# A graph attention kernel: 32-row bands, a ring of four half buffers, and six of eight tiles' message rows kept

### What is the reference?

```python
proj_s = feature @ W_s.T
proj_t = feature @ W_t.T
z = proj_s[src] + proj_t[dst]
z = jnp.where(z >= 0, z, NEG_SLOPE * z)
e = (z @ W_attn.T)[:, 0]
m = jax.ops.segment_max(e, src, num_segments=n)
e_exp = jnp.exp(e - m[src])
denom = jax.ops.segment_sum(e_exp, src, num_segments=n)
alpha = e_exp / denom[src]
msg = feature[src] * alpha[:, None]
agg = jax.ops.segment_sum(msg, dst, num_segments=n)
```

### Which lines change?

The tiles of a half are dealt to four groups of 256 consecutive edges, and each group has a band of 32 rows of `proj_t` instead of the common window of 128: the one-hot is [32 rows x 256 edges] per group, four groups stacked on the partitions, and its matmul has 32 rows of contraction at a tile position of its own. The gathered rows have a ring of four half buffers in place of two. Six tiles of a half are gathered wide, stored and looked up, and two are gathered again. The tables of a half are summed one step later, and the clearing of `moe_in` moves from the score pass to the message pass. The setup finds the least destination of each group. The diff, cut to its core:

```diff
-    PAD_NODE = NP - 1
+    PAD_NODE = N if TAIL < P else NP - 1
...
-    KEEP = 4
+    KEEP = 6
+    RING = 4
+    GROUPS_W = 4
+    GROUP_ROWS = P // GROUPS_W
+    GROUP_EDGES = HALF * P // GROUPS_W
...
-                by_half = dst_f[:, 0:ET].rearrange("p (k t) -> p k t", t=HALF)
-                v.tensor_reduce(dst_range[:, 0, :], by_half, AX.X, ALU.min).then_inc(s_range, 1)
+                by_half = dst_f[:, 0:ET].rearrange("p (k j g) -> p k j g", g=GROUPS_W, j=HALF // GROUPS_W).rearrange("p k j g -> p g k j")
+                v.tensor_reduce(dst_range[:, 0, :, :], by_half, AX.X, ALU.min).then_inc(s_range, 1)
...
-        wide_w = m.take(2, KEEP, ZW + D)
-        thin_w = m.take(2, max(1, HALF - KEEP), ZW)
+        taken = [(m.take(KEEP, ZW + D), m.take(HALF - KEEP, ZW) if KEEP < HALF else None) for _ in range(RING - 1)]
+        w_idx = [m.take(HALF).bitcast(I32) for _ in range(RING)]
...
# GpSimd, score pass
                         hold(g, s_idx, k + 1, s_held)
-                        hold(g, s_kst[h], 8 * (k - h), s_held)
+                        hold(g, s_kst[r], 4 * (k - r), s_held)
                         for u in range(HALF):
                             if u % GATHERS == 0:
-                                hold(g, s_z, HALF * (k - 2) + u + GATHERS, s_held)
+                                hold(g, s_z, HALF * (k - RING) + u + GATHERS, s_held)
...
# TensorE, score pass
+                        for q in range(GROUPS_W):
+                            rows_q = slice(q * GROUP_ROWS, (q + 1) * GROUP_ROWS)
+                            wait(pe, s_sc, HALF * k + first + q - 3)
+                            pe.matmul(psum[:, Z_BANK[q], 0:ZW], hot_T[h][rows_q, j * P:(j + 1) * P], t_win[rows_q, h, :], start=True, stop=False,
+                                      tile_position=(q * GROUP_ROWS, 0))
+                        for q in range(GROUPS_W):
+                            u = first + q
                             if u % GATHERS == 0:
-                                wait(pe, s_in[h][u // GATHERS], 8 * GATHERS * (k - h) + 16 * GATHERS)
-                            wait(pe, s_sc, HALF * k + u - 3)
-                            pe.matmul(psum[:, Z_BANK[u % 4], 0:ZW], hot_T[h][:, u * P:(u + 1) * P], t_win[:, h, :], start=True, stop=False)
-                            pe.matmul(psum[:, Z_BANK[u % 4], 0:ZW], ident[:, :], source_rows(h, u, ZW), start=False, stop=True).then_inc(s_z, 1)
+                                wait(pe, s_in[r][u // GATHERS], 4 * GATHERS * (k - r) + 16 * GATHERS)
+                            pe.matmul(psum[:, Z_BANK[q], 0:ZW], ident[:, :], source_rows(r, u, ZW), start=False, stop=True).then_inc(s_z, 1)
...
-                    def step(k, h):
-                        sum_z(k + 1, 1 - h, 0, 2)
+                    def step(k, j):
+                        h = j % 2
+                        sum_z(k + 1, 1 - h, (j + 1) % RING, 0)
                         spread(k, h)
-                        sum_z(k + 1, 1 - h, 2, HALF)
-                        tables(k, h)
+                        if not (isinstance(k, int) and k == 0):
+                            tables(k - 1, 1 - h)
+                        sum_z(k + 1, 1 - h, (j + 1) % RING, 1)
...
# VectorE, score pass
-                        v.tensor_scalar(hot_T[h], dst_row[h], win_base[:, span(k, 1)], row_id[:, :], ALU.subtract, ALU.is_equal).then_inc(s_hotT, 1)
+                        v.tensor_scalar(hot_T[h], dst_row[h], group_id[:, span(k, 1)], None, ALU.is_equal).then_inc(s_hotT, 1)
...
+                        wait(v, s_ex2, k)
                         for u in range(HALF):
                             weighted_sum(k + 1, 1 - h, u)
-                            if u == 1:
+                            if u == 1 and not ending:
+                                hot(k + 2, h)
+                            if u == 4:
                                 running_max(k, h)
-                            if u == 3:
-                                if not ending:
-                                    hot(k + 2, h)
-                                if not first:
-                                    merge(k - 1, 1 - h)
-                            if u == 5:
+                            if u == 5 and not first:
+                                merge(k - 1, 1 - h)
+                            if u == 6:
                                 one_hots(k + 1, 1 - h)
                         half_top(k + 1, 1 - h)
-                        if not ending:
-                            indices(k + 3, 1 - h)
+                        if not isinstance(k, int) or k + 1 + RING < HALVES:
+                            indices(k + 1 + RING, (j + 1) % RING)
...
# SyncE, score pass
                         hold(sp, s_hotT, k - 1, s_held)
-                        sp.dma_start(dst_row[h], edge_rows[1, span(k * HALF * P, HALF * P)].partition_broadcast(P)).then_inc(s_dstr[h], 16)
+                        sp.dma_start(dst_row[h],
+                                     edge_rows[1, span(k * HALF * P, HALF * P)].rearrange("(g c) -> g c", c=GROUP_EDGES).unsqueeze(1)
+                                     .to_broadcast([GROUPS_W, GROUP_ROWS, GROUP_EDGES])).then_inc(s_dstr[h], 16)
                         hold(sp, s_z, HALF * (k - 1), s_held)
-                        base = sp.value_load(win_nodes[0:1, span(k, 1)], min_val=0, max_val=NP)
-                        sp.dma_start(t_win[:, h, :], proj_t[bass.ds(base, P), :]).then_inc(s_tw[h], 16)
+                        for q in range(GROUPS_W):
+                            base = sp.value_load(group_base[0:1, span(GROUPS_W * k + q, 1)], min_val=0, max_val=NP)
+                            sp.dma_start(t_win[q * GROUP_ROWS:(q + 1) * GROUP_ROWS, h, :], proj_t[bass.ds(base, GROUP_ROWS), :]).then_inc(s_tw[h], 16)
+
+                    def keep(k, r):
+                        for g in range((KEEP + GATHERS - 1) // GATHERS):
+                            hold(sp, s_in[r][g], 4 * GATHERS * (k - r) + 16 * GATHERS, s_held)
+                        sp.dma_start(kept_rows[span(k, 1), :, :, :].rearrange("k p u c -> p (k u) c"), taken[r][0][:, :, ZW:ZW + D]).then_inc(s_kst[r], 16)
...
-                    clear(moe_in[NT * P:NE * SLOTS, :])
...
# SyncE, message pass
-                        sp.dma_start(lo_row[h], edge_rows[2, span(k * HALF * P, KEEP * P)].partition_broadcast(P)).then_inc(s_lor[h], 16)
+                        lows_k = edge_rows[2, span(k * HALF * P, HALF * P)].rearrange("(g j c) -> j g c", j=HALF // GROUPS_W, c=P)
+                        for j in range(LOW_PARTS):
+                            n = min(GROUPS_W, KEEP - GROUPS_W * j)
+                            sp.dma_start(lo_row[h].rearrange("p (u c) -> p u c", c=P)[:, GROUPS_W * j:GROUPS_W * j + n, :],
+                                         lows_k[j, 0:n, :].partition_broadcast(P)).then_inc(s_lor[h], 16)
...
                         load_x(i - 1)
+                        clear(moe_in[span(i * P, P), :])
```

More of the change, by code:

```diff
@@ L431, in _ @@
+                dve.done(v.tensor_reduce(whole_range[0:HALVES, 1:2], extremes[0:HALVES, 1, :], AX.X, ALU.max))
+                dve.done(v.tensor_tensor(spans[0:HALVES, 0:GROUPS_W], extremes[0:HALVES, 1, :], extremes[0:HALVES, 0, :], ALU.subtract))
                 dve.then(v.tensor_tensor(bound[0:1, 2:3], bound[0:1, 2:3], bound[0:1, 3:4], ALU.add))
+                dve.done(v.tensor_tensor(spans[0:HALVES, GROUPS_W:], whole_range[0:HALVES, 1:2], whole_range[0:HALVES, 0:1], ALU.subtract))
                 dve.then(v.tensor_scalar(bound[0:1, 2:3], bound[0:1, 2:3], SCORE_BOUND * SLOPE / (1.0 - SLOPE), None, ALU.is_gt))
+                dve.then(v.tensor_scalar(spans[0:HALVES, GROUPS_W:], spans[0:HALVES, GROUPS_W:], float(GROUP_ROWS - P), None, ALU.add))
@@ L439, in _ @@
-                dve.then(v.tensor_copy(win_base[:, 0:HALVES], psum[:, 3, 0:HALVES]))
-                dve.done(v.tensor_copy(attn_col[:, :], psum[:, 3, HALVES + 1:HALVES + 1 + DC]))
-                dve.done(v.tensor_scalar(fits[:, :], psum[:, 3, HALVES:HALVES + 1], 0.5, None, ALU.is_lt))
+                dve.done(v.tensor_copy(group_base.rearrange("p (k g) -> p g k", g=GROUPS_W), bases[0:1, 0:GROUPS_W, :]))
+                for q in range(GROUPS_W):
+                    rows_q = slice(q * GROUP_ROWS, (q + 1) * GROUP_ROWS)
+                    dve.done(v.tensor_scalar(group_id[rows_q, 0:HALVES], bases[rows_q, q, :], row_in_group[rows_q, :], None, ALU.add))
@@ L598, in graph_transformer_kernel @@
         m = Arena()
-        w_idx = [m.take(HALF).bitcast(I32) for _ in range(2)]
-        wide_w = m.take(2, KEEP, ZW + D)
-        thin_w = m.take(2, max(1, HALF - KEEP), ZW)
+        taken = [(m.take(KEEP, ZW + D), m.take(HALF - KEEP, ZW) if KEEP < HALF else None) for _ in range(RING - 1)]
+        w_idx = [m.take(HALF).bitcast(I32) for _ in range(RING)]
+        attn_w = m.take(ZW)
+        m = Arena(x_all[:, :, :].rearrange("p t c -> p (t c)"), NT * D)
```

(136 more changed lines are left out.)

106 lines of the change are left out of this document (63 added, 43 removed).

### What did one profiled run look like?

How to read it: one execution, slowest core, us unless ns; L and a number is a source line. 1 busy time by engine, 2 the same in 40 slices (tenths; PEclk the granted TensorE clock), 3 DMA queues, 4 the chain that set the end, 5 groups by cost and what they waited for, 6 DMA issues and landing times. The chain is left out here.

```text
span 3505.0 us, 49628 instructions
## 1 busy us (share of the span) xinstructions
PE 2550.0 (73%) x10777; PEld 1970.0 (56%) x10777; DVE 1553.7 (44%) x6405; ACT 645.6 (18%) x2062; POOL 1481.1 (42%) x1433
## 2 busy tenths in 40 slices
PE   2966776676767676776758888888886716999960
PEld 1535665565656565655646666666664614575740
DVE  4443444344444444434437666667675510000027
ACT  2741111111111111111111111111111411212110
POOL 0015544554545545455536666666663140000026
PEclk9978888887887878888879989999999758999985
DMA  4336666665656656555546666666662112212113
GB/s 157 126 117 215 186 193 187 194 201 179 203 182 184 189 167 180 174 173 176 179 112 176 183 176 173 182 179 181 182 177 72 32 66 102 85 59 85 58 48 112
DMA packets 332663, 525.62 MB, mean 150 GB/s; under 512 B 43078, under 2 KB 245520, under 8 KB 332496
## 3 DMA queue, kind: packets, MB, share of 16 engines
q1 hardware_dynamic: 244816, 292.67, 26.0%
q0 software_dynamic: 87808, 232.50, 24.4%
HBM read 403.84 MB, written 121.18 MB: 150 GB/s over the span
## 5 line engine op out<-in xcount | busy, mean ns | idle before, releaser
L644 POOL DMA_INDIRECT pool_mem<-node_tab,pool_mem x784 | 783.3, 999 | 985.0 <-issue 548.3
L749 PE MATMUL psum<-pool_mem,x_all 128*128 128x258 f32 x1568 | 580.7, 457 | 430.1 <-DVE pool_mem L827 283.1
L827 DVE SCALAR_TENSOR_TENSOR pool_mem<-psum,pool_mem 128x258 f32<-128x258 f32 x784 | 320.0, 424 | 854.9 <-remote 546.5
L749 PEld LDWEIGHTS psum<-pool_mem,x_all 128*128 128x128 f32 x1568 | 333.0, 228 | 510.6 <-DVE pool_mem L827 290.5
L750 PE MATMUL psum<-pool_mem,ident 128*128 128x258 f32 x1568 | 549.9, 437 | 0.0
L1304 PE MATMUL psum<-pool_mem 128*128 128x256 f32 x1568 | 433.4, 437 | 107.6 <-DVE pool_mem L1433 67.4
L1143 POOL DMA_INDIRECT pool_mem<-node_tab,pool_mem x392 | 377.8, 964 | 292.3 <-issue 146.5
L1304 PEld LDWEIGHTS psum<-pool_mem 128*128 128x128 f32 x1568 | 337.7, 221 | 172.9 <-DVE pool_mem L1433 70.9
L750 PEld LDWEIGHTS psum<-pool_mem,ident 128*128 128x128 f32 x1568 | 352.6, 225 | 69.3
L1973 POOL DMA_INDIRECT pool_mem<-moe_out,slot_in x49 | 77.6, 1584 | 507.8 <-PEq L1966 493.2
L686 ACT ACTIVATE x_all<-x_all,neg_max 128x8 f32<-128x8 f32 x98 | 29.8, 304 | 1329.6 <-DVE neg_max L838 1105.6
(11 more groups left out here) (226 smaller groups left out, 2847.9 us busy)
## 6 DMA issues: line engine op xcount, KB each, us to landing
x_all<-edge_rows SPq DMA_DIRECT2D x98, 512.0 KB
kept_rows<-pool_mem SPq DMA_DIRECT2D x98, 512.0 KB
pool_mem<-kept_rows SPq DMA_DIRECT2D x98, 512.0 KB
pool_mem<-edge_rows SPq DMA_DIRECT2D x98, 256.0 KB
pool_mem<-node_tab,pool_mem POOLq DMA_INDIRECT x1176
pool_mem<-in_L_ffn_w_dram SPq DMA_DIRECT2D x16, 1024.0 KB, 7.5
node_tab<-pool_mem SPq DMA_DIRECT2D x49, 258.0 KB, 2.4
pool_mem<-proj_t SPq DMA_DIRECT2D x98, 129.0 KB
```

What stands on the lines that cost most here:

```text
L644: g.indirect_dma_start(source_rows(h, u, ZW + D), None, node_tab, bass.IndirectOffsetOnAxis(ap=w_idx[h][:, u:u + 1], axis=0)).then_inc(s_i ...
L749: pe.matmul(psum[:, Z_BANK[u % 4], 0:ZW], hot_T[h][:, u * P:(u + 1) * P], t_win[:, h, :], start=True, stop=False)
L827: v.scalar_tensor_tensor(out=dot_w[:, u % 4, :], in0=psum[:, Z_BANK[u % 4], 0:ZW], scalar=0.0, in1=attn_w, op0=ALU.max, op1=ALU.mult, accu ...
```

### What were the times without the change?

| | before |
|---|---|
| median of three runs (lowest to highest) | 3505.16 us (3497.49 to 3506.46) |
| profiled execution | 3506.85 us, span 3505.0 us |
| PE, PEld, DVE, ACT, POOL busy, share of the span | 73%, 56%, 44%, 18%, 42% |
| granted TensorE clock, mean | 0.847 |
| DMA | 525.62 MB, mean 150 GB/s |
| bytes on the gather and scatter queue (q0) | 232.50 MB, 24.4% of 16 engines |
| bytes on the other queue (q1) | 292.67 MB, 26.0% of 16 engines |

### Did it help?

The edit cost 3.3% of the run time.

The changed kernel takes 3609.98 us (median of ten runs, 3595.43 to 3634.54) against 3494.95 us for the kernel before (ten runs, 3479.47 to 3514.21). The ratio is 1.033, 95% interval 1.030 to 1.036: slower by 3.3%. Its profiled execution took 3607.84 us.

A forecast was written before the change was run, and what follows sets the result against it. The score pass was taken to be bound by GpSimd (10.1 us a half) or the transfers (9.6 us), estimated together at 11.8 us. The sum was 3505 - 382 + 64 + 8 = 3195 us, range 3060 to 3330.

The forecast's parts named there:

- 382 us less in the score pass: Score pass: four buffers take GpSimd's pauses off the path, saving 3.9 us in each of 98 halves, 382 us less.
- 64 us more in the message pass: Message pass: six looked-up tiles instead of four add an estimated 1.3 us a pair over 49 pairs, 64 us more.
- 8 us more in the setup: Setup: the finer bands add some 8 us of small VectorE steps.
- forecast 11.8: Score pass: estimated us per half, down from 15.7, as limits of 10.1 and 9.6 us do not overlap perfectly.
- another way to a loss: Queued window loads hold score halves at 15.7 us, message pass loses 2 us a pair: near 3605 us; slower given 0.04.
- Four buffers take these pauses off the path: Score pass: buffers handed back late cause GpSimd's pauses; four remove them, taking a half from 15.7 to 11.8 us.
- GpSimd's 10.1 us per half: Score pass: time GpSimd itself needs for eight gathers, 8 x (0.96 + 0.30), one of two candidates for the next limit.
- TensorE and VectorE lie below this: Score pass: neither engine was taken to limit a half, both lying below the estimated 11.8 us.
- The bytes are not the limit: Score pass: added 0.52 MB and removed 0.48 MB per half leave the transfer floor near 9.6 us, below GpSimd's 10.1.

### Why was the prediction wrong?

I had forecast 3195 us, range 3060 to 3330; 3609.98 us were measured, slower instead of faster. The sum had three terms: 382 us less in the score pass, 64 us more in the message pass, 8 us more in the setup. By the two profiles the score pass took 154.8 us more (17.1 us a half, where I had forecast 11.8), everything behind the last score 63.9 us less, and the setup 10.1 us more.

**The main cause of the measured loss is the 32-row bands.** With the bands alone undone (one window of 128 rows, its one load and full-height one-hot matmuls), and ring, order and six kept tiles left as changed, the kernel took 1.000 times the time before (0.997 to 1.003) instead of 1.033, and its score pass 1564.8 us instead of 1679.9. That is as much as the whole loss, 115 us.

The traces show where it lies. On the mean of 95 halves a half takes 17.0 us with bands and 15.8 without. The scores of the first four tiles take 5.5 against 5.6 us, the wait from the fourth to the fifth score 7.6 against 5.7 us, the last three scores 3.9 against 4.5 us. In that one wait the fifth tile's result is late: its score starts 4.8 us after the start of its identity matmul with bands and 2.5 us without.

It does not lie in the array's changes between 32-row and full-height matmuls as such. The four 32-row matmuls of a group do run side by side (eight records in 0.72 us, where the eight full-height records that follow take 2.01 us). The full-height weight load behind a group then waits 0.34 us at the high clock and 0.66 us at the low one, 1.0 us a half in all. Still, at the high clock the one-hot and identity matmuls of a half's second four tiles take 2.66 us from first to last with bands and 3.71 us without (medians of 88 and 90 halves). Only where the kinds changed at every matmul did the changes set the time: the half was 22.3 us long, at the low clock throughout. Nor does the lower clock with bands (0.70 in the score pass, against 0.85) show as lost time: it is low in the first four tiles (0.50 to 0.52 on the mean, against 0.71 to 0.75 without bands), and their scores take no longer; in the second four it is 0.96 with bands and 0.95 to 0.98 without. The prediction had named another way to a loss, in which the four small window loads that belong to the bands queue behind the gathers and hold a half at 15.7 us. They do not stand among TensorE's waits: from 400 to 1,700 us its weight loads for the one-hot matmuls waited 420.6 us for VectorE's scores, 44.0 us for nothing that the profile shows, and never for a window load. That this way was to end at 3605 us, near the measured time, is luck, since the half grew beyond 15.7 us and the message pass became faster, not slower. Why the bands make the fifth result later is open.

The Trainium skill, in "TensorE: Matmul & The Clock Gate", section "The mechanism" of its part on packing small matmuls, says that a weight load overlaps running matmuls only when its row group differs. The trace agrees where a full-height load follows 32-row matmuls: it waits 0.34 or 0.66 us. It does not agree where the height stays the same: in the kernel before, a full-height load starts at 1002.21, inside two full-height matmul records that run from 1001.93 to 1002.60. The section also lets a load go ahead into a background weight buffer, which the records do not show; by the row group alone the waits here cannot be told.

**"Four buffers take these pauses off the path" was the step that failed.** I read GpSimd's pauses of 12.05 and 4.59 us as lost to two buffers that came back late, and took GpSimd's 10.1 us per half as the next limit. With two buffers put back alone in the changed kernel the half was 17.4 us, with four 17.1: the ring is worth 0.3 us, not 3.9. The trace of the kernel before says the same. What a longer ring can take away there is TensorE's wait for gathered rows, in the 1,300 us from 400 to 1,700 (us, times, longest):

```profile
PE psum L749 <- DMA pool_mem<-node_tab,pool_mem: 60.6, 33, 4.0
```

That is 0.7 us a half. In the changed kernel no wait for gathered rows is left in this stretch, and the half is longer. GpSimd was waiting for the consumers, and a longer ring only lets it wait further ahead.

**"TensorE and VectorE lie below this" was wrong as well.** TensorE alone was busy 929.73 us in the 83 halves of the stretch that I had read, 11.2 us a half, which leaves hardly any room for a wait below the forecast 11.8. With the gathers replaced by plain loads of as many bytes from fixed rows, nothing of GpSimd left in the score pass, a half still took 12.7 us: that is the matmuls, at 0.74 of the clock, and the scores taking turns over four banks. I had judged them by busy time and not by the chain between the two engines.

**A wait that I had not seen.** In the kernel before, most of VectorE's waits for the sums are put down to "remote", to no instruction recorded as ending then:

```profile
DVE pool_mem L827 <- remote: 546.5, 80, 17.0
```

Most of it is time in which TensorE's results reach VectorE late while GpSimd gathers. In the changed kernel the fifth tile's score starts 4.8 us after its identity matmul's recorded start, with plain loads 1.1 us (means of 95 halves). One added wait, which puts a pause of GpSimd where these results are due, brought the changed kernel from 1.033 to 0.959 times the time before and that delay to 1.4 us. The 17.1 us of a half are thus 12.7 us that stay without gathers and 4.4 us that go with them. Gathering alone does not make the results late: with the one-hot and the identity matmul of each tile in turn, at the low clock, every such score started 1.38 us after its matmul, in the middle of gathers too.

**The message pass: wrong sign.** I expected a pair of halves to grow by 1.3 us for two more looked-up tiles per half. It fell from 17.0 to 15.7 us. With four kept tiles put back alone it is 16.5 us, so 0.8 us of this come from keeping six; the rest is open. The look-ups did cost VectorE more work (it is busy 0.80 of the stretch, against 0.68), but two gathers fewer per half were worth more, although GpSimd was not the busiest engine. TensorE's clock rose from 0.90 to 0.99, and no wait for its results by "remote" is listed any more; with four kept tiles put back two of them are there again, 117.5 and 108.7 us in 600. That this is the same effect as in the score pass is argued from the traces; no run isolates it.

**What held.** The bytes are not the limit: with four kept tiles the transfers of the score pass fell from 173 to 141 GB/s and the half stayed at 17.2 us. The setup grew by 10 us, where I had said 8.

Open: the score pass without bands is still 1564.8 us against 1525.1 before. The order in fours, the later table sums and the ring's new burst times remain for these 40 us, and they were not separated. What holds the results back is not known: the runs show that it takes GpSimd's gathers and that it depends on when TensorE works among them.

### What carries over to other kernels?

An engine that pauses before its next batch is not short of buffers if the engine that frees them is the slow one; first ask what the consumer waits for, and read waits that the profile puts down to nothing as the first suspects. Matmuls that become shorter gain nothing if the wait behind them grows: look at when the result is used, not only at when the matmul ends. And do not alternate small packed matmuls with full-height ones one by one. Where one engine issues gathers in long bursts, try a wait that puts its pause where the consumer's results are due before trying more buffers; here it took the kernel from 1.033 to 0.959 times the time before.

### What did the runs show of the hardware that was not expected?

While GpSimd issued indirect gathers, TensorE's results were often seen by VectorE several microseconds after the recorded matmuls. In the changed kernel a score that came late (over 2 us after the start of its identity matmul, from 400 to 1,500 us) started 1.9 us after GpSimd's last gather on the median; in the kernel before, half of the late ones came while gathers still went on. With plain loads by SyncE at a higher DMA share (0.73 against 0.59) the delay was gone (at most 1.4 us for the fifth tile). It was also absent where TensorE ran at the low clock throughout, changing between 32-row and full-height matmuls, with GpSimd gathering as before (1.38 us). The profile does not tell the mechanism.

TensorE, recorded as busy in 1500.00 of 1500.00 us, was granted 0.50 of its clock throughout, when every matmul changed between 32 and 128 rows. A full busy row is no sign of a full clock.
